# Selective-scan layers with mixture of experts: other states for GpSimd's products, SiLU from PSUM, and a reordered start

## The diff under test

GpSimd's products with B move from states 2, 6, 9, 12 to 2, 4, 10, 12. Ln of softplus moves from slot 12 to slot 11. The second half of z is no longer copied to SBUF: SiLU reads it from PSUM, and SiLU of z becomes two instructions. At the start, the first tile of x and the weights of layer 0 are loaded first, step 0 is prepared before tiles 1 and 2 are transposed, and the load of the residual and the zeroing of the sorted rows are cut up and issued during the steps.

```diff
-AT_EXP, AT_LN = 11, 12
+AT_EXP, AT_LN = 11, 11
-ON_POOL = (2, 6, 9, 12)
+ON_POOL = (2, 4, 10, 12)
+ZERO_PARTS, ZERO_FROM = 9, 9
+RESIDUAL_PER_STEP = 2
-        z_raw, conv = sp_exp, sp_relu
+        z_raw, conv = sp_exp[:, 0, :], sp_relu
...
+            sp.dma_start(x_stage[:, 0], x_t[0]).then_inc(x_loaded[0], 16)
+            for dst, src in ((ident_sb[:, :], ident), (w_u_sb[:, 0:1], w_u[:, 0:1]), (conv_place(0, 1), conv_rows(0, 1)),
+                             (chan_sb[:, :, :, :], chan)):
+                sp.dma_start(dst, src).then_inc(w_first, 16)
+            for dst, src in ((w_z_sb[:, :, :], w_z), (w_x_sb[:, :, :, :], w_x), (minus_sb[:, :], minus),
+                             (w_delta_sb[DT_ROWS, :, :], w_delta), (a_sb[:, :], a_log), (sel_sb[:, :, :], sel),
+                             (w_u_sb[:, 1:LAYERS], w_u[:, 1:LAYERS]), (conv_place(1, LAYERS), conv_rows(1, LAYERS)),
                              (w_out_sb[:, :, :, :], w_out), (w_r_sb[:, :], w_r)):
                 sp.dma_start(dst, src).then_inc(w_loaded, 16)
-            for t in range(2):
-                sp.dma_start(x_stage[:, t], x_t[t]).then_inc(x_loaded[t], 16)
+            sp.dma_start(x_stage[:, 1], x_t[1]).then_inc(x_loaded[1], 16)
...
-            sp.dma_start(residual[:, :, :], x.rearrange("s (b p) d -> p (s b) d", p=P)).then_inc(residual_loaded, 16)
...
+                for t in range((s - 1) * RESIDUAL_PER_STEP, s * RESIDUAL_PER_STEP):
+                    if 0 <= t < tiles:
+                        load_residual(t)
+                if ZERO_FROM <= s < ZERO_FROM + ZERO_PARTS:
+                    zero_part(s - ZERO_FROM)
+
+            load_x(2, 0)
             sp.wait_ge(w_loaded, 16 * WEIGHT_DMAS)
-            for t in range(2, STREAMS + 1):
-                load_x(t, t - 2)
             store_c(0, 0)
...
+            for t in range(3, STREAMS + 1):
+                load_x(t, t - 2)
...
-            pe.wait_ge(w_loaded, 16 * WEIGHT_DMAS)
-            for p in range(STREAMS - 1):
-                project_in(p, p)
+            pe.wait_ge(w_first, 16 * FIRST_DMAS)
+            project_in(0, 0)
             pe.wait_ge(taps_ready, D_CONV)
             pe.wait_ge(skip_made, 1)
             for h in range(HALVES):
                 project_u(0, 0, h)
                 finish_u(0, 0, h)
+            pe.wait_ge(w_loaded, 16 * WEIGHT_DMAS)
...
             for h in range(HALVES):
                 project_delta(0, 0, h)
+            for p in range(1, STREAMS - 1):
+                project_in(p, p)
             project_u(1, 1, 0)
             finish_u(1, 1, 0)
...
-            def take_z(p, h):
-                if h == 0:
-                    wait(act, delta_ready, p)
-                act.wait_ge(z_mm, 2 * p + h + 1)
-                act.copy(z_raw[:, h, :], ps_j[:, :]).then_inc(z_taken, 1)
+            def take_z(p):
+                wait(act, delta_ready, p)
+                act.wait_ge(z_mm, 2 * p + 1)
+                act.copy(z_raw[:, :], ps_j[:, :]).then_inc(z_taken, 1)
...
             def silu_z(p, k):
                 wait(act, gate_ready, p - 1)
-                act.wait_ge(z_taken, 2 * p + 2)
-                act.activation(z_gate[:, k % 2], z_raw[:, :, :], ACT.Silu).then_inc(z_ready, 1)
+                act.wait_ge(z_mm, 2 * p + 2)
+                act.activation(z_gate[:, k % 2, 1, :], ps_j[:, :], ACT.Silu).then_inc(z_taken, 1)
+                act.wait_ge(z_taken, 2 * p + 1)
+                act.activation(z_gate[:, k % 2, 0, :], z_raw[:, :], ACT.Silu).then_inc(z_ready, 1)
...
+            dve.wait_ge(w_first, 16 * FIRST_DMAS)
+            for c in range(D_CONV):
+                dve.tensor_tensor(w_tap_sb[:, 0, c, :], w_u_sb[:, 0], conv_w_sb[:, 0, c, :], ALU.mult).then_inc(taps_ready, 1)
             dve.wait_ge(w_loaded, 16 * WEIGHT_DMAS)
             for c in range(D_CONV):
-                dve.tensor_tensor(w_tap_sb[:, :, c, :], w_u_sb, conv_w_sb[:, :, c, :], ALU.mult).then_inc(taps_ready, 1)
+                dve.tensor_tensor(w_tap_sb[:, 1:LAYERS, c, :], w_u_sb[:, 1:LAYERS], conv_w_sb[:, 1:LAYERS, c, :],
+                                  ALU.mult).then_inc(taps_ready, 1)
```

More of the change, by code:

```diff
@@ L209, in layer_stack_moe @@
         expert_of = sb("expert_of", [P, sorted_blocks], I32)
-        names = ["w_loaded", "bias_loaded", "x_loaded0", "x_loaded1", "zeroed", "a_neg", "a_ready",
+        names = ["w_first", "w_loaded", "bias_loaded", "x_loaded0", "x_loaded1", "zeroed", "a_neg", "a_ready",
                  "in_mm", "out_mm", "u_mm", "z_mm", "x_mm", "delta_mm",
@@ L224, in layer_stack_moe @@
                  "x2_ready", "stats2", "mv2", "var2_s", "rstd2_s", "o_ready", "stored0", "stored1"]
-        (w_loaded, bias_loaded, x_loaded0, x_loaded1, zeroed, a_neg, a_ready,
+        (w_first, w_loaded, bias_loaded, x_loaded0, x_loaded1, zeroed, a_neg, a_ready,
          in_mm, out_mm, u_mm, z_mm, x_mm, delta_mm,
@@ L244, in layer_stack_moe @@
         gathered = [gathered0, gathered1, gathered2, gathered3]
-        WEIGHT_DMAS = 12
+        FIRST_DMAS, WEIGHT_DMAS = 4, 10
         MAX_FOUND = 3
@@ L289, in _ @@
         def _(sp):
[L290 to L294, removed]
+            taps_of_layer = D_CONV * D_INNER
@@ new lines, in conv_rows, with conv_place @@
+            def conv_rows(lo, hi):
+                return conv_w.rearrange("(a f) -> a f", a=1)[:, lo * taps_of_layer:hi * taps_of_layer].to_broadcast(
+                    [P, (hi - lo) * taps_of_layer])
+            def conv_place(lo, hi):
+                return conv_w_sb[:, lo:hi].rearrange("p l c e -> p (l c e)")
+            sp.dma_start(x_stage[:, 0], x_t[0]).then_inc(x_loaded[0], 16)
+            for dst, src in ((ident_sb[:, :], ident), (w_u_sb[:, 0:1], w_u[:, 0:1]), (conv_place(0, 1), conv_rows(0, 1)),
+                             (chan_sb[:, :, :, :], chan)):
+                sp.dma_start(dst, src).then_inc(w_first, 16)
@@ L299, in _ @@
             sp.dma_start(b_r_sb[:, :], b_r.rearrange("(a e) -> a e", a=1).to_broadcast([P, EXPERTS])).then_inc(bias_loaded, 16)
-            sp.dma_start(residual[:, :, :], x.rearrange("s (b p) d -> p (s b) d", p=P)).then_inc(residual_loaded, 16)
             sp.wait_ge(zeroed, 1)
-            sp.dma_start(sorted_x.ap().rearrange("(b p) d -> p b d", p=P),
-                         zero_rows[:, :].unsqueeze(1).to_broadcast([P, sorted_blocks, D_MODEL])).then_inc(pad_zeroed, 16)
+            zero_blocks = sorted_blocks // ZERO_PARTS
@@ L306, in store_c, with load_residual, zero_part @@
+            def load_residual(t):
+                sp.dma_start(residual[:, t * BLK:(t + 1) * BLK, :], x_t[t]).then_inc(residual_loaded, 16)
+            def zero_part(i):
+                sp.dma_start(sorted_x.ap()[i * zero_blocks * P:(i + 1) * zero_blocks * P].rearrange("(b p) d -> p b d", p=P),
+                             zero_rows[:, :].unsqueeze(1).to_broadcast([P, zero_blocks, D_MODEL])).then_inc(pad_zeroed, 16)
             def store_c(p, k):
@@ L398, in project_in @@
                     wait(pe, in_ready, p)
+                    if p > 0:
+                        pe.wait_ge(sp_abs, 4)
                 else:
@@ L440, in project_u @@
                 if h == 0:
-                    pe.wait_ge(in_ready, min(max(p + 2, STREAMS - 1), steps) if isinstance(p, int) else p + 2)
+                    if is_step(p, 0):
+                        pe.wait_ge(in_ready, 1)
+                    else:
+                        pe.wait_ge(in_ready, min(max(p + 2, STREAMS - 1), steps) if isinstance(p, int) else p + 2)
                     if layer_of(k - 3) == LAYERS - 1 and not (isinstance(p, int) and p < 3):
@@ L755, in step @@
                             take_u(s + 1, k + 1, 1)
-                        if n in (AT_TAKE_Z, AT_TAKE_Z + 1):
-                            take_z(s + 1, n - AT_TAKE_Z)
+                        if n == AT_TAKE_Z:
+                            take_z(s + 1)
                         if n == AT_SILU:
@@ L776, in step @@
                         take_in(s + STREAMS - 1, k + STREAMS - 1)
[L778 to L783, removed]
+            act.wait_ge(w_first, 16 * FIRST_DMAS)
+            take_in(0, 0)
             for h in range(HALVES):
                 take_u(0, 0, h)
-            for h in range(HALVES):
-                take_z(0, h)
+            take_z(0)
             silu_u(0, 0)
@@ L797, in _ @@
             softplus_ln(0)
+            act.wait_ge(w_loaded, 16 * WEIGHT_DMAS)
+            act.activation(a_exp[:, :], a_sb[:, :], ACT.Exp).then_inc(a_neg, 1)
+            act.wait_ge(a_neg, 1)
+            act.mul(a_sb[:, :], a_exp[:, :], -1.0).then_inc(a_ready, 1)
+            for p in range(1, STREAMS - 1):
+                take_in(p, p)
             act.wait_ge(a_ready, 1)
@@ L876, in add_residual @@
                 dve.wait_ge(out_mm, t + 1)
-                dve.wait_ge(residual_loaded, 16)
+                dve.wait_ge(residual_loaded, 16 * tiles)
                 rows = residual[:, bass.ds(t * BLK, BLK), :]
@@ L1140, in _ @@
```

(2 more changed lines are left out.)

## The computation

```python
def mamba_layer(x, wi, cw, cb, wx, wdt, bdt, Alog, Dp, wo):
    u, z = split(x @ wi.T)                       # 128 -> 2 x 256
    u = silu(causal_conv(u, cw) + cb)            # 4 taps
    dt, Bm, Cm = split(u @ wx.T)                 # 64, 16, 16
    delta = softplus(dt @ wdt.T + bdt)
    A = -exp(Alog)
    # for each of 16 states n: h = exp(delta*A_n)*h + (delta*u)*B_n ; y += h*C_n
    y = (y + u * Dp) * silu(z)
    return y @ wo.T
# x: 32 sequences x 256 x 128, fp32; 4 layers, then
x = layernorm(x + layers(x))
x = layernorm(x + moe(x))                        # top-1 of 8 experts, 128 -> 512 -> 128, gelu
```

## Baseline

| What | Value |
| --- | --- |
| Median of 3 runs | 3940.07 us |
| Profiled execution: time, span | 3938.79 us, 3937.0 us |
| Busy: VectorE, GpSimd, PE, ScalarE | 88%, 85%, 84%, 59% |
| Scan of one state (VectorE) | 2276 ns |
| Product with B on VectorE, on GpSimd | 1199 ns, 2353 ns |
| Product with C on GpSimd | 2421 ns |
| Decays of one state (ScalarE, two instructions) | 1.30 us |
| ScalarE's SiLU block, from 1072.72 to 1077.32 | table load 1.28, SiLU of u 1.06, SiLU of z 1.04, table load 1.28 us |
| Copy of one half of z, Ln of softplus | 0.57 us, 1.04 us |

### Profiler output for the unedited kernel

The page is one execution under the profiler, slowest core; times in us unless marked ns, Lnnn a source line. Parts: engine busy times, 40 slices in busy tenths (PEclk is TensorE's granted clock), DMA queues, the critical chain, the costliest instruction groups (busy, mean ns, idle before and its releaser), DMA issues. The chain is left out here.

```text
span 3937.0 us, 37599 instructions
## 1 busy us (share of the span) xinstructions
PE 3301.8 (84%) x8972; PEld 1458.0 (37%) x8972; DVE 3467.9 (88%) x2562; ACT 2316.7 (59%) x3458; POOL 3344.6 (85%) x1514
## 2 busy tenths in 40 slices
PE   3899989899989889899889898999998889964580
PEld 1333333333333333333333333333333333324580
DVE  1999999999999999999999999999999999993235
ACT  2666666666666666666666666666666666621230
POOL 0999999999999999999999999999999999973207
PEclk8999999999999999999999999999999999985795
DMA  6332333333333333333333233333233333320222
GB/s 187 104 103 92 102 101 101 103 104 102 98 101 103 102 102 98 95 105 108 102 101 100 93 102 103 102 104 102 92 100 101 100 103 101 97 89 24 60 62 80
DMA packets 241047, 386.75 MB, mean 98 GB/s; under 512 B 25376, under 2 KB 69792, under 8 KB 240448
## 3 DMA queue, kind: packets, MB, share of 16 engines
q1 hardware_dynamic: 236736, 375.98, 31.3%
q0 software_dynamic: 4096, 8.40, 0.7%
HBM read 362.26 MB, written 22.02 MB: 98 GB/s over the span
## 5 line engine op out<-in xcount | busy, mean ns | idle before, releaser
L1099 POOL TENSOR_TENSOR ch<-h_state,c_bcast 128x1024 f32<-128x1024 f32 x1024 | 2462.4, 2421 | 239.0 <-DVE h_state L899 235.6
L899 DVE TENSOR_TENSOR_SCAN h_state<-ps_decays,dbu 128x1024 f32<-128x1024 f32 x1024 | 2315.8, 2276 | 76.3 <-ACT ps_decays L738 76.3
L503 PE MATMUL ps_sum<-ch,ident_sb 128*128 128x512 f32 x4096 | 1924.9, 597 | 20.7 <-DVE gated L871 20.0
L738 ACT ACTIVATE ps_decays<-delta,a_sb 128x510 f32<-128x510 f32 x2048 | 1322.1, 679 | 934.8 <-DVE h_state L899 932.7
L503 PEld LDWEIGHTS ps_sum<-ch,ident_sb 128*128 128x128 f32 x4096 | 764.7, 191 | 851.1 <-issue 819.6
L888 DVE TENSOR_TENSOR dbu<-du,ps 128x1024 f32<-128x1024 f32 x768 | 921.0, 1199 | 33.3 <-PE ps L495 30.9
L1109 POOL TENSOR_TENSOR dbu<-du,b_bcast 128x1024 f32<-128x1024 f32 x256 | 602.5, 2353 | 0.1
L495 PE MATMUL ps<-bc_parts,sel_sb 96*128 96x512 bf16 x768 | 296.3, 386 | 273.0 <-DVE dbu L888 271.9
L432 PE MATMUL ps<-layer_in,w_tap_sb 128*128 128x512 f32 (+3 forms) x1024 | 482.8, 594 | 3.0 <-ACT sp_relu L720 1.4
L432 PEld LDWEIGHTS ps<-layer_in,w_tap_sb 128*128 128x128 f32 x1024 | 195.5, 191 | 250.7 <-issue 248.9
L495 PEld LDWEIGHTS ps<-bc_parts,sel_sb 96*128 96x128 bf16 x768 | 74.2, 97 | 566.7 <-DVE dbu L888 401.1
(11 more groups left out here) (110 smaller groups left out, 2046.7 us busy)
## 6 DMA issues: line engine op xcount, KB each, us to landing
c_bcast<-bc_hbm SPq DMA_DIRECT2D x1024, 256.0 KB, 3.2
b_bcast<-bc_hbm SPq DMA_DIRECT2D x256, 256.0 KB, 3.7
sorted_x<-zero_rows SPq DMA_DIRECT2D x1, 4608.0 KB, 33.8
u<-sorted_x SPq DMA_DIRECT2D x18, 256.0 KB, 2.9
sorted_y<-u SPq DMA_DIRECT2D x18, 256.0 KB, 2.4
x_stage<-in_x SPq DMA_DIRECT2D x16, 256.0 KB, 4.0
bc_hbm<-dt_rows SPq DMA_DIRECT2D x64, 64.0 KB, 2.9
out<-z_gate SPq DMA_DIRECT2D x16, 256.0 KB, 2.4
```

The lines of the kernel that those rows point to most:

```text
L503: last = pe.matmul(ps_y[h], ident_sb[:, :], ch[:, n % RING, h, :], start=(n == 0), stop=(n == D_STATE - 1))
L738: act.activation(ps_decays[:, n % 2, h * T:(h + 1) * T].rearrange("p (s t) -> p s t", s=SPT)[:, :, 1:SEQ], delta[:, k % 2, h, :].rearrange ...
L899: dve.tensor_tensor_scan(h_state[:, n % RING, :], ps_decays[:, n % 2, :], dbu[:, n % RING, :], 0.0, ALU.mult, ALU.add).then_inc(scanned, 1)
L1099: pool.tensor_tensor(ch[:, n % RING], h_state[:, n % RING, :].rearrange("p (h t) -> p h t", h=HALVES), c_bcast[:, n % C_RING, :].unsqueeze ...
```

## A guess before measuring

VectorE was taken to bound the layer steps. From 3940 us, about -70 net in 64 steps (decays and Ln gained, TensorE's broadcasts lost) and -23 at the start gave 3847 us, 3812 to 3890 in 8 of 10 cases.

## On the chip

The edit hardly moved the run time (-0.36%).

The changed kernel takes 3922.61 us (median of 19 runs, 3907.35 to 3937.01) against 3940.07 us (19 runs, 3934.95 to 3943.36): the ratio is 0.9964, 95% interval 0.9953 to 0.9975. That is 17 us faster, where 93 were forecast.

The account below looks back on a forecast made before the run.

Parts of the forecast that it names:

- The step that failed: Layer steps: GpSimd's products keep up with the scans, with little to spare at state 12; no cost in time given.
- The decays: VectorE's waits at back-to-back scans 7 and 8, behind ScalarE's SiLU block: nearly all 75.0 us expected to go.
- Ln one slot sooner: VectorE's wait for the softplus Ln: with Ln before the decay of state 13, its 19.4 us go too.
- TensorE: Broadcasts in slots 4, 5 and 6 and a later x projection: 0.4 us a step, some 25 us, added to 29.0.
- The start: Before the first scan: tap matmuls at about 25, 27 us sooner; work ahead of the first broadcast gives back about 4; net -23.

## Review

### Why the prediction was wrong

Forecast were 3847 us, 3812 to 3890; measured were 3922.61. The direction was right, the size was not. The main cause: one VectorE instruction per step, the sum that makes delta, went from 1356 to 3188 ns, 117 us in all.

- **The step that failed: VectorE's own instructions were taken as fixed, and GpSimd was asked only whether its products keep up.** They do: no scan waits for GpSimd. But the sum of softplus's two parts (two SBUF tiles, 128x1024) is held up while GpSimd has an instruction in progress: in these traces it ends about 1.08 us after that instruction's end, in all but one step of the changed kernel. With B products on states 10 and 12, GpSimd runs seven instructions without a gap from its product of state 7 on (7 x 2.31 = 16.2 us), and VectorE reaches the sum after 14.1 us, 0.26 us after the seventh has begun. So the sum takes 3188 ns in place of 1356, 204.0 us in place of 86.8: 117 us, the main cause of the missing gain. With only GpSimd's B product of state 10 moved back to 9, the kernel took 3836.8 us and the sum 1740 ns; with the states left and GpSimd's product of state 11 with C cut into two instructions of half the size, it took 3835.37 us and the sum 2137 ns. Both changes leave the work as it is. The Trainium skill, "SBUF — State Buffer", section "SBUF: two separate sides", has VectorE and GpSimd share one port pair, which goes to whichever starts first, a VectorE instruction with two SBUF inputs or a GpSimd instruction that reads SBUF, for its whole length, while the other stands still. This case agrees: the sum was held up by about 2.1 us in a step (once by 4.4) and GpSimd by about 1 us, and the products and the gate, which read one operand from PSUM, kept their 1199 ns.
- **The decays: the size right, the reason only in part.** 75 us of waits were forecast to go, because with state 4 in place of 6 VectorE would have more work ahead of the decay of state 7. The changed kernel shows none; the page has 76.3 us before (43.9 in front of the scan of state 7, 32.4 in front of that of state 8) and 0.0 after. With all four of GpSimd's states as before and the rest of the change kept, 79.6 us came back, so it is the states and not the split SiLU that removed them. But with 4 in place of 6 and 9 kept, only the waits in front of scan 7 went; 25.5 us in front of scan 8 stayed. These went with 10 in place of 9, the move that the prediction gave no effect of its own and that brought the long sum. State 4 in place of 6 is worth 79.6 us by itself (3916.35 against 3836.8 us); state 10 in place of 9 then costs 86.
- **Ln one slot sooner: forecast 19.4 us, worth nothing.** The wait for Ln went and the sum grew: with the old states and Ln one slot sooner 86.8 us of sums became 111.3. With Ln put back in its old slot the changed kernel took 3925.15 us. Ln and GpSimd are two conditions of one start, and GpSimd's comes last.
- **TensorE: 11 us more in place of 25, and not where it was forecast.** Forecast were 25 us more of late broadcasts, from crowded slots 4 to 6; measured were 11 (30.4 to 41.3 us between 100 and 3500 us, in 75 waits in place of 128). Between the first step and the last, no product in slots 4 to 8 waits. The waits stand in slots 0 and 2 (3.9 and 36.1 us): with the long sum TensorE has nothing to do for 3.27 us, in some steps its clock falls behind that gap (last section), and it is late when the tap matmuls of slots 14 to 1 come. With the product of state 9 on GpSimd in place of 10, slots 4 to 6 just as full, these waits were 25.0 us over the whole execution, against 51.1 in the changed kernel.
- **The start: right, within 2.4 us.** Taps forecast at 25 us, measured at 25.82; first scan forecast 23 us sooner, measured 25.4, as the work now ahead of the first broadcast gives back 0.8 us of the taps' 26.2 and not 4.

The steps add up: +117 us in the sum, -96 of recorded idle time (76.3 + 19.8), +11 for TensorE make +32. The spacing of starts shows 0.08 us more for each wait that went than the idle column does (from 1146.87 the scan's spacing of 2.20 leads to 1149.07; the sum started at 1149.46, 0.39 us later, with 0.31 recorded). 188 waits for decays and Ln went and 53 for TensorE, 241 x 0.08 = 19 us: another -19. That leaves +13, against +11.2 measured between first and last scan; with the start's -25.4 the whole is -14, and the spans of the two profiled executions differ by 15.2.

### What to carry to other kernels

In this kernel the VectorE instruction that reads two SBUF tiles had a GpSimd instruction's end as a hidden condition: no wait shows it, only a longer busy time. So before work is moved to GpSimd, count its instructions back to back up to each such VectorE instruction and see on which side of a GpSimd boundary VectorE arrives; if it is the wrong side, shift one product, or cut the GpSimd instruction that is in the way. And when waits vanish but the time stays, compare the mean length of every group of instructions of the two kernels before anything else.

### What the runs showed that was not expected

The long sum also costs clock: TensorE's mean over an execution was 0.959 to 0.961 in the 13 runs of the kernel before and 0.932 to 0.946 in those of the changed kernel. One slow step of the changed kernel (54.6 us in place of 53.0), as stretches with TensorE's granted clock third from the end, and then TensorE's timeline in it:

```profile
2412.00:2416.00 4.00, 0.73 (x3) 0.17 (x2) 4.00 (x3) 1.62 (x3) 4.00 (x2) 0.87 0.56 183
2416.00:2420.00 4.00, 4.00 (x6) 1.65 (x6) 4.00 (x3) 1.30 (x2) 4.00 (x3) 0.50 0.21 79
2420.00:2423.00 3.00, 3.00 (x6) 1.27 (x5) 3.00 (x3) 1.30 (x2) 3.00 (x2) 0.70 0.09 33
2423.00:2426.00 3.00, 3.00 (x9) 1.35 (x8) 2.72 (x2) 1.30 (x2) 2.11 (x2) 1.00 0.37 124
...
2410.68 1.88 PE L530 MATMUL ps_sum<-ch,ident_sb 128*128 128x512 f32 x4
2415.83 0.61 PE L522 MATMUL ps<-bc_parts,sel_sb 96*128 96x512 bf16 x1 [3.27 <-DVE dbu L919]
2416.23 3.62 PE L530 MATMUL ps_sum<-ch,ident_sb 128*128 128x512 f32 x4
```

TensorE, idle for 3.27 us while VectorE sits in the sum, comes back at the 1.2 GHz level, and four matmuls of a state sum take 3.62 us in place of 1.88. It has not caught up when the tap matmuls fill slots 14 to 1, and in slot 2 a B product of VectorE, at 2431.86, waits 1.38 us. Not every step pays this: a gap of 3.29 us at 2850 us was followed by four matmuls in 1.88. That goes with the wide spread of the changed kernel: its fastest run, 3907.35 us, had a mean clock of 0.946, its slowest, 3937.01 us, 0.932. With the sum short (state 9 in place of 10) the gap was 1.85 us, the clock between 160 and 3300 us 1.00, and the runs lay within 5 us (3834.99 to 3839.68). With the product of state 11 in two halves the gap was about 2.18 us, and in some steps the clock still fell: behind the one that ends at 478.17 us it was 0.50 from 479.0 to 482.4, and four matmuls took 3.04 us. Why the same gap lowers the clock in one step and not in another was not tried and stays open.
